# Two biases of a graph network's layers: from GpSimd additions to one-row TensorE products

## The chip, the cores and the metric

The kernel runs on one core of a Trainium2 chip. The metric is the device time of one execution in microseconds, from the first to the last instruction with what lies around it.

## What is computed

The reference takes 50000 nodes of 256 features and 12500 random links, each used in both directions, with a loop at each node. Four layers follow each other, each with a residual and a layer norm:

```
edge_index = jnp.stack([src, dst])
x = _layernorm(x + _L0_gnn_ref(x, edge_index, ...))   # two hops of means, two products, prelu
x = _layernorm(x + _L1_gnn_ref(x, src, dst, ...))     # 8 heads: sent = x@W_s + b_s, received = x@W_r + b_r
x = _layernorm(x + _L2_gnn_ref(x, edge_index, ...))   # 4 heads, then out = (agg + bias) @ Wp + bp
x = _layernorm(x + _L3_gnn_ref(x, edge_index, ...))   # 4 heads, relu, unit norm
return x
```

The message bias is `b_s` of the second layer. It sits in every message; since the weights of a node's messages sum to 1, it reaches the output of the layer as one row added to every node. The projection bias is `bias @ Wp + bp` of the third layer, also one row for all nodes.

## The kernel before

Nodes that take part in a link are sorted into 50 groups of 4 x 128 rows (a group is a tile of 128 partitions x 4 chunks x 256 features). All other nodes have only their own loop and go through a dense path in 49 background tiles of the same size. Seven passes run over the 50 groups. Passes 0 to 3 carry the hops of the first layer (pass 3 ends it, with its norm), pass 4 is the second layer, pass 5 the third, pass 6 the fourth. In pass 3 and 4 the group's rows after the norm are x1 and x2. They are stored to memory as the residual for the next layer, and also transposed and multiplied with the next layer's weights into a table from which the next pass gathers.

The order of work on each engine is fixed when the program is built. `schedule` lists every part of the work with a length in microseconds, its predecessors and a rank; `Plan.run` then places parts one after the other, the earliest possible start first, and the lower rank where starts lie within 0.1 us of each other. Link parts have the number of their group as rank, the dense tiles come far behind them and fill gaps. Each engine then issues its parts in that order and waits on semaphores. A changed length or a removed part therefore can move any other part.

The names around the change. `res` is a ring of three buffers that hold a group's rows; `norm` (ScalarE, line 1354) scales them. `tp0`, `tp1` are the transposes on TensorE (line 965), `tab0`, `tab1` the products into the table by `half_product` (line 974), each for two chunks of 128 rows into one PSUM bank; ScalarE copies them out (line 1373). In pass 3, `r0`, `r1` are the products with `wr`, to which VectorE adds the row `br` (line 2000); `ez`, `ew`, `es` (lines 2009 to 2018 on VectorE, 2407 on GpSimd) make the score of a node with itself. The hop products (lines 1056 and 1059) form a chain: ScalarE copies row 0 of one product into the next operand (line 1316). `x1a`, `x1b` (lines 1979, 1984, 1933) add the residual and make the sums of the norm, `sqv` the squares (line 1206), `rs` on GpSimd the power (line 2390). In pass 4 GpSimd multiplies a group's own rows with their weights (line 2413). In pass 5, `tz` transposes the aggregate and `wp0`, `wp1` multiply it with `wp` (line 1178); VectorE adds the residual `xo` (line 2207).

The biases enter through `xb` on GpSimd (line 2419): after the norm and after both transposes have read the group, it adds one row to all 128 x 1024 elements of the group's `res`, in pass 3 the message bias `bs_c`, in pass 4 the projection bias `bc`. SP's store `xst` (line 2614) waits for it and writes the residual with the bias in it. Both rows are centred (their mean is taken out) in the prologue, and the unbiased table is compensated by `br`, into which the prologue adds the message bias.

Of the kernel before, what the change touches and what calls it, by code (L numbers as in the profile page):

```python
# [6 lines left out]
P = 128  # L7
# [9 lines left out]
K = 4  # L17
# [184 lines left out]
def schedule(nd, ng, raw):  # L202
# [72 lines left out]
    for p in range(7):  # L275
# [9 lines left out]
        for i in range(ng):  # L285
# [80 lines left out]
            if p == 5:  # L366
                put(("T", "tz", q), 0.6, here("Vmerge"), bank="ring", emptied=here("Stz"))
                put(("S", "tz", q), 0.58, here("Ttz") + prior("Twp1"))
                for h in range(2):
                    put(("T", f"wp{h}", q), 1.05, here("Stz"), bank="ring", emptied=here(f"Vwp{h}"))  # L370
                    put(("V", f"wp{h}", q), 0.69, here(f"Twp{h}", "Yxo") + room)
                put(("S", "sq", q), 1.75, here("Vwp0", "Vwp1") + [("V", "ss", q - 2)] * (i >= 2))
                put(("V", "ss", q), 0.2, here("Ssq") + [("G", "rs", q - 2)] * (i >= 2))
                put(("G", "rs", q), 1.05, here("Vss") + [("S", "norm", q - 2)] * (i >= 2))
                put(("S", "norm", q), 1.75, here("Grs"))
            if p in (3, 4, 5):
                if p < 5:
                    put(("G", "xb", q), 2.5, here("Ttp0", "Ttp1"))
                put(("Y", "xst", q), 0.35, here("Snorm" if p == 5 else "Gxb"), landing=3.0)
                b = ring("xl", q)  # L380
                used = {3: [("T", "r1"), ("T", "tab1")], 4: [("T", "tab1")], 5: [("T", "tab3")]}
                for c in range(2):
                    put(("T", f"tp{c}", q), 0.6, here("Snorm"), bank="ring", emptied=here(f"Stp{c}"))
                    put(("S", f"tp{c}", q), 0.58, here(f"Ttp{c}") + gone(b, used))
                b = ring("tab", q)
                parts, te = (4, "V") if p == 5 else (2, "S")
                if i == 0 and p == 4:
                    put(("G", "ones", q), 5.0, [("Y", "patch", p)])
                for k in range(parts):
                    put(("T", f"tab{k}", q), {3: 1.85, 4: 1.2, 5: 1.0}[p], here("Stp0", "Stp1"), bank="ring", emptied=here(f"{te}tab{k}"))  # L390
                    put((te, f"tab{k}", q), {3: 0.6, 4: 0.6, 5: 0.4}[p], here(f"Ttab{k}") + (here("Gones") if i == 0 and p == 4 else []) + gone(b, {3: [("Y", "tst"), ("V", "ez")], 4: [("Y", "tst")], 5: [("Y", "tst")]}))
                put(("Y", "tst", q), 0.35, here(*[f"{te}tab{k}" for k in range(parts)]), landing=3.0)
# [70 lines left out]
def build_program(nc, a, out):  # L463
# [52 lines left out]
    with ctx:  # L516
# [41 lines left out]
        nb2 = sb("nb2", [P, 2])  # L558
        bs_c = sb("bs_c", [P, FEAT])
        bc = sb("bc", [P, FEAT])  # L560
# [53 lines left out]
        with ExitStack() as tmp:  # L614
# [13 lines left out]
            b1_bc = tb("b1_bc", [P, 2, P])  # L628
            bs_raw = tb("bs_raw", [P, FEAT])
            bp_raw = tb("bp_raw", [P, FEAT])  # L630
# [24 lines left out]
            for i in range(1, bits):  # L655
# [28 lines left out]
            zeros = tb("zeros", [lanes, half * P])  # L684
            (seg, src_r, raw_r, last_r, inv_r, open_r, other_r, total_r, host_r, own_r, out_r, want_r) = (
                tb(f"row_{t}", [lanes, half, P]) for t in ("seg", "src", "raw", "last", "inv", "open", "other", "total", "host", "own", "out", "want"))

            def reused(t, s):
                return t[0:lanes, s * half * P:(s + 1) * half * P].rearrange("g (k m) -> g k m", k=half)

            pull_a, pull_b = reused(dst_f, 0), reused(dst_f, 1)
            steps_x, step_x, host_x = reused(dst_x, 0), reused(dst_x, 1), reused(src_x, 0)
            block_f = tb("block_f", [lanes, half])
# [273 lines left out]

        def half_product(eng, name, q, h, rows_t, w, width=FEAT):

            o = free_bank(eng, name, q)  # L970
            for k in (2 * h, 2 * h + 1):
                here = o[:, (k % 2) * width:(k % 2 + 1) * width]
                for c in range(2):
                    i = T.matmul(here, rows_t[:, c, k * P:(k + 1) * P], w[:, c, :], start=(c == 0), stop=(c == 1))
            i.then_inc(at("t_fill"), 1)
# [64 lines left out]
        def tensor_link(eng, part):  # L1040
# [19 lines left out]
            elif name[:3] == "up0":  # L1060
                eng.wait_ge(at("l_mean"), 2 * q + 2)
                turn_rows(eng, name, q, h, res_of(q))
            elif name[:3] == "up1":
                for c in range(2):
                    eng.wait_ge(at("s_out"), ev_no[f"up0{c}", q])
                first_product(eng, name, q, h, up_a)
            elif name[:3] == "up2":
                for f in range(2):
                    eng.wait_ge(at("v_out"), ev_no[f"up1{f}", q])
                half_product(eng, name, q, h, h_a, w2)  # L1070
            elif name[:2] == "tp":
                if p == 5:
                    eng.wait_ge(at("g_x3"), i + 1)
                else:
                    eng.wait_ge(at("l_ln"), ln_of(q) + 1)
                turn_rows(eng, name, q, h, res_of(q))
            elif name[:3] == "tab":
                for c in range(2):
                    eng.wait_ge(at("s_out"), ev_no[f"tp{c}", q])
                rows_t = xl_t[:, large["xl"].slot(q)]  # L1080
                if p == 3:
                    half_product(eng, name, q, h, rows_t, ws)
                elif p == 4:
                    half_product(eng, name, q, h, rows_t, t2w, g2.flat + 2 * heads2)
                else:
                    chunk_product(eng, name, q, h, rows_t, t3w, g3.width)
            elif name in ("r0", "r1"):
                for c in range(2):
                    eng.wait_ge(at("s_out"), ev_no[f"tp{c}", q])
                half_product(eng, name, q, h, xl_t[:, large["xl"].slot(q)], wr)  # L1090
            else:
                tensor_gat(eng, name, h, q)
# [8 lines left out]
        def tensor_gat(eng, name, h, q):  # L1101
# [68 lines left out]
            elif name == "tz":  # L1170
                eng.wait_ge(at("g_o"), j + 1)
                turn_rows(eng, name, q, 0, z[:, par, 0:K * P].rearrange("p (k f) -> p k f", k=K))
            elif name[:2] == "wp":
                eng.wait_ge(at("s_out"), ev_no["tz", q])
                o = free_bank(eng, name, q)
                for k in (2 * h, 2 * h + 1):
                    here = o[:, (k % 2) * FEAT:(k % 2 + 1) * FEAT]
                    m = T.matmul(here, zt[:, k * P:(k + 1) * P], wp[:], start=True, stop=True)
                m.then_inc(at("t_fill"), 1)
# [258 lines left out]
        def vector_prep(eng):  # L1438
# [18 lines left out]
            V.memset(awb[:], 0.0)  # L1457
            V.tensor_tensor(br[:], br[:], bs_raw[:], ALU.add)
            done(V.memset(t3b[:], 0.0))
# [32 lines left out]
            V.tensor_tensor(bc[:], bank(2)[:, 0:FEAT], bp_raw[:], ALU.add)  # L1492
            V.tensor_copy(bs_c[:], bs_raw[:])
            V.tensor_copy(wp[:], wp_raw[:])
# [31 lines left out]
            V.tensor_copy(c2[:], bank(5)[:, 0:FEAT])  # L1526
            V.memset(d_b[:], 0.0)
            V.memset(d_r[:], 1.0)
            V.memset(d_bn[:], 0.0)
# [130 lines left out]
        def vector_rows(eng, step):  # L1660
# [41 lines left out]
            elif step == "rowsc":  # L1702
# [5 lines left out]
                V.tensor_scalar(host_x, other_r[:], -1.0, 1.0, ALU.mult, ALU.add)  # L1708
                V.tensor_tensor(want_r[:], total_r[:], other_r[:], ALU.subtract)
                done(V.tensor_tensor(inv_r[:], inv_r[:], other_r[:], ALU.mult))  # L1710
# [3 lines left out]
                done(V.tensor_scalar(inv_r[:], inv_r[:], 1.0, None, ALU.add))  # L1714
                V.tensor_copy(steps_x, want_r[:])
                V.tensor_copy(tail_x[:], tail_f[:])
# [625 lines left out]
        def gpsimd_link(eng, part):  # L2342
# [65 lines left out]
            elif name == "mine":  # L2408
# [5 lines left out]
                G.tensor_copy(own_f[:, :, g1.flat:g1.ext], weight).then_inc(at("g_w"), 1)  # L2414
            elif name == "xb":

                eng.wait_ge(at("l_ln"), ln_of(q) + 1)
                eng.wait_ge(at("t_fill"), max(fill_no["tp0", q], fill_no["tp1", q]) + 1)
                G.tensor_tensor(res_of(q), res_of(q), over((bs_c if p == 3 else bc)[:], K), ALU.add).then_inc(at("l_xb"), 1)
            elif name == "out":  # L2420
# [30 lines left out]
        def sync_prep(eng):  # L2451
# [28 lines left out]
            load(a_raw[:], spread_row(a["L0_gnn_a"], 1))  # L2480
            load(bs_raw[:], spread_row(a["L1_gnn_b_s"].rearrange(hk_row), FEAT))
            load(br[:], spread_row(a["L1_gnn_b_r"].rearrange(hk_row), FEAT))
# [40 lines left out]
        def sync_link(eng, part):  # L2523
# [85 lines left out]
            elif name == "xst":  # L2609
                if p == 5:  # L2610
                    eng.wait_ge(at("g_x3"), i + 1)
                else:
                    eng.wait_ge(at("l_xb"), q - stop_a + 1)
                eng.dma_start(slot_rows({3: x1_t, 4: x2_t, 5: x3_t}[p], i), res_of(q)).then_inc(res_landed(q)[0], 16)
# [48 lines left out]
```

## Time and profile before

| | |
|---|---|
| time, median of 3 runs | 5700.24 us (5695.51 to 5706.94) |
| the profiled execution | 5707.27 us, span 5704.8 us |
| TensorE, matmul | 4337.5 us busy, 76% |
| TensorE, weight load | 3184.7 us, 56% |
| VectorE | 3875.7 us, 68% |
| ScalarE | 3044.6 us, 53% |
| GpSimd | 3439.0 us, 60% |
| mean granted clock of TensorE | 0.825 of full speed |

### The profile page before, as it was taken

The page shows a single profiled execution, that of the slowest core. Times are in us where ns is not written, and L with a number is a line of the kernel's source. Part 1 is how long each engine was busy: PE and PEld are TensorE (multiplying, and loading weights), DVE is VectorE, ACT ScalarE, POOL GpSimd, SP SyncE. Part 2 cuts the span into 40 slices and gives each one's busy share as a digit, 9 for nine tenths or more (in the row PEclk, how much of TensorE's full clock was granted, in tenths as well). Part 3 has the DMA queues.
Part 4 walks back from the last instruction along what each step waited for, and adds up shares of the span by engine and source line. Part 5 has one row for each costly group of instructions (what it writes and reads, how often), then busy time and mean ns, then how long its engine had stood idle before and what let it go on. Part 6 is the DMA issues. An engine that isn't in the chain of part 4 may idle for free. (4 is left out here: it accounts for less than half of the span.)

```text
span 5704.8 us, 78807 instructions
## 1 busy us (share of the span) xinstructions
PE 4337.5 (76%) x19370; PEld 3184.7 (56%) x19370; DVE 3875.7 (68%) x10667; ACT 3044.6 (53%) x8955; POOL 3439.0 (60%) x2982
## 2 busy tenths in 40 slices
PE   0344348899999988888888889888889988555654
PEld 0111125567667666667666666676677777444443
DVE  8522213345677778788777787778778787588886
ACT  0133234455799866666555555555555556356555
POOL 2577777753477776666646666666544334377775
PEclk9555569999999999999998888888899998655555
DMA  1578644443467655455434444544344444355453
GB/s 40 157 261 258 206 134 133 132 140 118 140 216 224 206 177 185 170 180 172 166 124 153 161 158 158 163 156 151 107 155 159 151 152 151 120 157 157 149 158 96
DMA packets 360218, 905.76 MB, mean 159 GB/s; under 512 B 69943, under 2 KB 144159, under 8 KB 359770
## 3 DMA queue, kind: packets, MB, share of 16 engines
q1 hardware_dynamic: 249578, 626.47, 32.0%
q0 software_dynamic: 110192, 274.25, 16.5%
q8 instruction: 166, 2.72, 0.2%
q14 instruction: 282, 2.31, 0.1%
HBM read 565.74 MB, written 340.13 MB: 159 GB/s over the span
## 5 line engine op out<-in xcount | busy, mean ns | idle before, releaser
L1059 PE MATMUL psum<-got,sf 128*128 128x256 f32 x1600 | 626.2, 479 | 468.9 <-ACT got L1316 421.0
L2310 POOL DMA_INDIRECT got<-tab,end_i x600 | 712.1, 1187 | 367.2 <-PE psum L1168 198.9
L2310 POOL DMA_INDIRECT got<-hop,end_i x600 | 632.8, 1055 | 378.6 <-issue 168.4
L1168 PE MATMUL psum<-got,sf 128*128 128x264 f32 (+2 forms) x1200 | 479.6, 490 | 366.0 <-DVE got L2035 279.1
L1059 PEld LDWEIGHTS psum<-got,sf 128*128 128x128 f32 x1600 | 318.1, 225 | 729.6 <-DMA got<-in_x,src_i 292.2
L1961 DVE TENSOR_TENSOR res<-psum,own 128x512 f32<-128x512 f32 x300 | 206.6, 689 | 517.9 <-DMA own<-in_x,own_i 228.0
L1316 ACT COPY got<-psum 1x256 f32<-1x256 f32 x796 | 280.7, 353 | 462.1 <-PE psum L1059 308.1
L1168 PEld LDWEIGHTS psum<-got,sf 128*128 128x128 f32 x1200 | 240.1, 242 | 486.3 <-DVE got L2035 337.9
L1302 ACT CAST sf<-s 128x512 f32<-128x512 uint8 x350 | 215.0, 615 | 439.8 <-DVE s L1950 211.7
L1206 ACT ACTIVATE squares<-res,l_sv 128x256 f32<-128x256 f32 x600 | 297.2, 496 | 243.6 <-DVE l_sv L1936 228.2
L1354 ACT ACTIVATE res<-res,l_mo 128x256 f32<-128x256 f32 x600 | 310.6, 588 | 131.1 <-DVE l_mo L1924 130.7
L1320 ACT ACTIVATE res<-res,invc 128x256 f32<-128x256 f32 x600 | 270.9, 498 | 117.5 <-DVE res L1961 116.8
L965 PE MATMUL psum<-ident,res 128*128 128x128 f32 x1600 | 236.0, 295 | 82.7 <-ACT res L1354 33.2
L1194 ACT COPY xl_t<-psum 128x512 f32<-128x512 f32 x400 | 216.0, 584 | 132.3 <-PE psum L965 131.4
L2338 POOL DMA_INDIRECT out<-hd,didx x196 | 208.7, 1065 | 117.0 <-ACT hd L1267 60.6
L2423 POOL DMA_INDIRECT out<-res,out_i x200 | 206.5, 1033 | 118.3 <-ACT res L1354 62.2
L965 PEld LDWEIGHTS psum<-ident,res 128*128 128x128 f32 x1600 | 197.6, 152 | 143.3 <-ACT res L1354 46.2
L2310 POOL DMA_INDIRECT x_in<-in_x,didx x196 | 210.1, 1072 | 103.3 <-issue 56.0
L2390 POOL TENSOR_TENSOR l_mo<-l_mo,power 128x4 f32<-128x4 f32 x150 | 169.3, 1129 | 154.2 <-DVE l_mo L1992 152.2
L2310 POOL DMA_INDIRECT own<-in_x,own_i x200 | 207.0, 1035 | 61.0 <-issue 60.1
L2310 POOL DMA_INDIRECT got<-in_x,src_i x200 | 201.8, 1009 | 61.5 <-issue 60.7
L2310 POOL DMA_INDIRECT ends<-ctab,src_i x200 | 199.3, 996 | 61.0 <-issue 59.7
(508 smaller groups left out, 12859.4 us busy)
## 6 DMA issues: line engine op xcount, KB each, us to landing
own<-hop SPq DMA_DIRECT2D x150, 512.0 KB
x_t<-res SPq DMA_DIRECT2D x150, 512.0 KB, 2.8
xo<-x_t SPq DMA_DIRECT2D x150, 512.0 KB, 3.8
hop<-res SPq DMA_DIRECT2D x100, 512.0 KB, 4.2
tab<-tab SPq DMA_DIRECT2D x50, 536.0 KB
own<-tab SPq DMA_DIRECT2D x50, 536.0 KB
r_t<-rec_b SPq DMA_DIRECT2D x50, 528.0 KB, 2.8
rec_b<-r_t SPq DMA_DIRECT2D x50, 528.0 KB, 3.7
```

The lines of the kernel that those rows point to most:

```text
L965: i = T.transpose(o[:, k * P:(k + 1) * P], src[:, k, c * P:(c + 1) * P], ident[:])
L1059: T.matmul(o, sf_of(q)[:, k * P:(k + 1) * P], got_of(q)[:, k * FEAT:(k + 1) * FEAT], start=(p < 3), stop=True).then_inc(at("l_agg"), 1)
L1168: T.matmul(bank(3 + k % 2)[:, 0:g.ext], sf_[:, k * P:(k + 1) * P], got_of(q)[:, k * g.width:k * g.width + g.ext], start=True, stop=True).t ...
L1194: S.copy(dst, filled_bank(eng, name, q)[:, 0:dst.shape[1]]).then_inc(at("s_out"), 1)
L1206: i = S.activation(squares[:, k, :], src[:, k, :], ACT.Square, bias=bias, scale=scale, accum_out=acc[:, k:k + 1])
L1302: S.copy(sf_of(q), s8_of(q)[:, 0:ROWS]).then_inc(at("l_sf"), 1)
L1316: S.copy(got_of(to)[0:1, c * FEAT:(c + 1) * FEAT], bank(3 + h // 2)[0:1, (h % 2) * FEAT:(h % 2 + 1) * FEAT]).then_inc(at("l_carry"), 1)
L1320: m = S.mul(res_of(q)[:, k, :], res_of(q)[:, k, :], invc[:, k, i:i + 1])
L1354: m = S.activation(res_of(q)[:, k, :], res_of(q)[:, k, :], ACT.Identity, bias=l_mo[:, par, 7, k:k + 1], scale=l_mo[:, par, 6, k:k + 1])
L1961: V.tensor_tensor(res_of(q)[:, two, :], bank(3 + h).rearrange("p (k f) -> p k f", k=2), by_chunk(own_of(q), FEAT)[:, two, :], ALU.add).the ...
L2310: eng.indirect_dma_start(out=dst, out_offset=None, in_=table, in_offset=bass.IndirectOffsetOnAxis(ap=idx, axis=0), bounds_check=rows_ - 1, ...
L2338: eng.indirect_dma_start(out=out, out_offset=bass.IndirectOffsetOnAxis(ap=didx[:, K * d + k:K * d + k + 1], axis=0), in_=hd[:, d % 3, k, : ...
```

## The change

`xb` is dropped. The store of x1 and x2 waits for the norm alone. In pass 3 the message bias enters the table: for each chunk a product of a row of ones (`one_row`, 1 x 128) with the bias row (1 x 256) opens the accumulation in PSUM, and the two products with `ws` add to it; the prologue no longer adds the bias to `br`. In pass 5 the same is done ahead of the product with `wp`, with row 0 of `bc`. The lengths of these parts in the plan grow by 0.43 us for a half. `bs` is now kept through the kernel, `bs_c` only through the prologue, and two rows of the prologue (`out_r`, `want_r`) use the storage of `flag`.

```diff
                 for h in range(2):
-                    put(("T", f"wp{h}", q), 1.05, here("Stz"), bank="ring", emptied=here(f"Vwp{h}"))
+                    put(("T", f"wp{h}", q), 1.48, here("Stz"), bank="ring", emptied=here(f"Vwp{h}"))
...
             if p in (3, 4, 5):
-                if p < 5:
-                    put(("G", "xb", q), 2.5, here("Ttp0", "Ttp1"))
-                put(("Y", "xst", q), 0.35, here("Snorm" if p == 5 else "Gxb"), landing=3.0)
+                put(("Y", "xst", q), 0.35, here("Snorm"), landing=3.0)
...
-                    put(("T", f"tab{k}", q), {3: 1.85, 4: 1.2, 5: 1.0}[p], here("Stp0", "Stp1"), bank="ring", emptied=here(f"{te}tab{k}"))
+                    put(("T", f"tab{k}", q), {3: 2.28, 4: 1.2, 5: 1.0}[p], here("Stp0", "Stp1"), bank="ring", emptied=here(f"{te}tab{k}"))
...
-        bs_c = sb("bs_c", [P, FEAT])
+        bs = sb("bs", [P, FEAT])
+        one_row = sb("one_row", [1, P])
...
-        def half_product(eng, name, q, h, rows_t, w, width=FEAT):
+        def half_product(eng, name, q, h, rows_t, w, width=FEAT, bias=None):
             o = free_bank(eng, name, q)
             for k in (2 * h, 2 * h + 1):
                 here = o[:, (k % 2) * width:(k % 2 + 1) * width]
+                if bias is not None:
+                    T.matmul(here, one_row[:], bias[0:1, :], start=True, stop=False)
                 for c in range(2):
-                    i = T.matmul(here, rows_t[:, c, k * P:(k + 1) * P], w[:, c, :], start=(c == 0), stop=(c == 1))
+                    i = T.matmul(here, rows_t[:, c, k * P:(k + 1) * P], w[:, c, :], start=(c == 0 and bias is None), stop=(c == 1))
...
-                    half_product(eng, name, q, h, rows_t, ws)
+                    half_product(eng, name, q, h, rows_t, ws, bias=bs)
...
-                    m = T.matmul(here, zt[:, k * P:(k + 1) * P], wp[:], start=True, stop=True)
+                    T.matmul(here, one_row[:], bc[0:1, :], start=True, stop=False)
+                    m = T.matmul(here, zt[:, k * P:(k + 1) * P], wp[:], start=False, stop=True)
...
-            V.tensor_tensor(br[:], br[:], bs_raw[:], ALU.add)
...
+            V.memset(one_row[:], 1.0)
...
-            elif name == "xb":
-
-                eng.wait_ge(at("l_ln"), ln_of(q) + 1)
-                eng.wait_ge(at("t_fill"), max(fill_no["tp0", q], fill_no["tp1", q]) + 1)
-                G.tensor_tensor(res_of(q), res_of(q), over((bs_c if p == 3 else bc)[:], K), ALU.add).then_inc(at("l_xb"), 1)
...
-                    eng.wait_ge(at("l_xb"), q - stop_a + 1)
+                    eng.wait_ge(at("l_ln"), ln_of(q) + 1)
```

## Rows read from the trace of the kernel before

**Rows 1.** Busy us by stage: PE, PEld, DVE, ACT, POOL, then clock, DMA share, GB/s.
```profile
1500.00:2000.00 500.00, 477.91 (x2052) 350.98 (x2051) 364.59 (x1059) 448.34 (x1456) 377.52 (x364) 0.99 0.67 214
2000.00:2976.00 976.00, 839.70 (x3693) 665.20 (x3692) 780.94 (x1640) 602.89 (x1673) 606.91 (x424) 0.94 0.49 169
...
3074.00:4055.00 981.00, 865.12 (x4679) 654.81 (x4680) 770.25 (x2232) 518.59 (x1453) 592.93 (x412) 0.86 0.46 153
4055.00:4550.00 495.00, 443.65 (x2459) 362.15 (x2457) 393.76 (x1364) 259.94 (x790) 212.28 (x199) 0.94 0.47 151
4550.00:4960.00 410.00, 325.85 (x1686) 269.94 (x1684) 285.40 (x1035) 197.28 (x617) 150.23 (x140) 0.84 0.43 141
4960.00:5704.00 744.00, 425.00 (x1504) 294.59 (x1504) 597.49 (x1815) 425.63 (x1512) 542.86 (x478) 0.51 0.46 143
```

**Rows 2.** Waits of TensorE, 2000 to 2976 us: total us, times, longest us.
```profile
PE psum L1056 <- ACT got L1316: 38.9, 19, 5.3
PE psum L1059 <- ACT got L1316: 34.6, 21, 4.8
PE psum L965 <- ACT res L1354: 30.4, 20, 4.7
```

**Rows 3.** Waits of ScalarE, 2000 to 2976 us.
```profile
ACT squares L1206 <- DVE l_sv L1936: 120.2, 41, 7.6
ACT tab L1373 <- PE psum L974: 88.1, 51, 3.4
```

**Rows 4.** Waits of TensorE, 3074 to 4055 us.
```profile
PE psum L1168 <- DVE got L2034: 82.3, 38, 5.3
```

**Rows 5.** Groups by shape: count, busy us, mean ns, idle before and releasers.
```profile
L2419 POOL TENSOR_TENSOR res<-res,bs_c 128x1024 f32<-128x1024 f32 x50 | 128.9, 2577 | 74.4 <-PE psum L965 70.2 <-ACT res L1354 3.8
L2419 POOL TENSOR_TENSOR res<-res,bc 128x1024 f32<-128x1024 f32 x50 | 128.2, 2563 | 132.8 <-PE psum L965 132.7
```

**Rows 6.** Line 2419 by itself: the list of who waited for it.
```profile
who waited for it (us, times):
busy tenths in 40 slices 0000000000000011111110111111000000000000
```

**Rows 7.** Waits of SP's queue, 2000 to 2976 us, then 3074 to 4055 us.
```profile
SPq L2614 <- POOL res L2419: 122.4, 27, 9.5
...
SPq L2614 <- POOL res L2419: 177.2, 46, 25.3
```

**Rows 8.** Timeline of pass 3: start us, duration us, engine, line.
```profile
2156.51 2.35 POOL L2419 TENSOR_TENSOR res<-res,bs_c 128x1024 f32<-128x1024 f32 x1 [0.25 <-PE psum L965]
...
2157.13 1.78 DVE L2018 SCALAR_TENSOR_TENSOR rec_b<-rec_b,ab,hostc 128x32 f32<-128x32 f32 x1
```

**Rows 9.** Two lines by themselves: shortest, median and longest ns, first and last start.
```profile
L1933 DVE SCALAR_TENSOR_TENSOR res<-res,xo x400: 412/420/5475, 1990.2 to 4036.1; 128x256 f32<-128x256 f32 x134
...
L2018 DVE SCALAR_TENSOR_TENSOR rec_b<-rec_b,ab,hostc x50: 250/252/2329, 2032.0 to 2990.9; 128x32 f32<-128x32 f32 x50
```

**Rows 10.** Timeline of pass 3: two half products, eight records each.
```profile
2506.72 1.89 PE L974 MATMUL psum<-ws,xl_t 128*128 128x256 f32 x8
...
2508.44 1.89 PE L974 MATMUL psum<-wr,xl_t 128*128 128x256 f32 x8
```

**Rows 11.** Timeline of pass 4: products of 16 columns, 8 and 128 rows.
```profile
3519.57 0.39 PE L1157 MATMUL psum<-ident,lgt 8*128 8x16 f32 x2
3519.89 0.40 PE L1156 MATMUL psum<-rec_b,sm 128*128 128x16 f32 x2
```

**Rows 12.** Groups by shape, VectorE, 2000 to 2976 us.
```profile
L1933 DVE SCALAR_TENSOR_TENSOR res<-res,xo 128x256 f32<-128x256 f32 x192 | 134.1, 752 | 1.7
...
L2018 DVE SCALAR_TENSOR_TENSOR rec_b<-rec_b,ab,hostc 128x32 f32<-128x32 f32 x48 | 22.5, 470 | 1.7
```

**Rows 13.** Groups by shape: GpSimd's other large operations in passes 3 and 4.
```profile
L2413 POOL TENSOR_TENSOR own<-own,pp 128x1024 f32<-128x1024 f32 x50 | 113.3, 2266 | 83.8 <-ACT pp L1390 83.7
...
L2407 POOL TENSOR_TENSOR z<-z,aw 128x1024 f32<-128x1024 f32 x34 | 84.2, 2476 | 62.5 <-DVE z L2012 62.3
```

More of the change, by code:

```diff
@@ L628, in build_program @@
             b1_bc = tb("b1_bc", [P, 2, P])
-            bs_raw = tb("bs_raw", [P, FEAT])
+            bs_c = tb("bs_c", [P, FEAT])
             bp_raw = tb("bp_raw", [P, FEAT])
@@ L684, in build_program @@
             zeros = tb("zeros", [lanes, half * P])
-            (seg, src_r, raw_r, last_r, inv_r, open_r, other_r, total_r, host_r, own_r, out_r, want_r) = (
-                tb(f"row_{t}", [lanes, half, P]) for t in ("seg", "src", "raw", "last", "inv", "open", "other", "total", "host", "own", "out", "want"))
+            (seg, src_r, raw_r, last_r, inv_r, open_r, other_r, total_r, host_r, own_r) = (
+                tb(f"row_{t}", [lanes, half, P]) for t in ("seg", "src", "raw", "last", "inv", "open", "other", "total", "host", "own"))
             def reused(t, s):
@@ L691, in build_program @@
             pull_a, pull_b = reused(dst_f, 0), reused(dst_f, 1)
+            out_r, want_r = reused(flag[:, 2, :], 0), reused(flag[:, 2, :], 1)
             steps_x, step_x, host_x = reused(dst_x, 0), reused(dst_x, 1), reused(src_x, 0)
@@ L1492, in vector_prep @@
             V.tensor_tensor(bc[:], bank(2)[:, 0:FEAT], bp_raw[:], ALU.add)
-            V.tensor_copy(bs_c[:], bs_raw[:])
+            V.tensor_copy(bs_c[:], bs[:])
             V.tensor_copy(wp[:], wp_raw[:])
@@ L1708, in vector_rows @@
                 V.tensor_scalar(host_x, other_r[:], -1.0, 1.0, ALU.mult, ALU.add)
-                V.tensor_tensor(want_r[:], total_r[:], other_r[:], ALU.subtract)
+                V.tensor_tensor(want_r, total_r[:], other_r[:], ALU.subtract)
                 done(V.tensor_tensor(inv_r[:], inv_r[:], other_r[:], ALU.mult))
@@ L1714, in vector_rows @@
                 done(V.tensor_scalar(inv_r[:], inv_r[:], 1.0, None, ALU.add))
-                V.tensor_copy(steps_x, want_r[:])
+                V.tensor_copy(steps_x, want_r)
                 V.tensor_copy(tail_x[:], tail_f[:])
@@ L2480, in sync_prep @@
             load(a_raw[:], spread_row(a["L0_gnn_a"], 1))
-            load(bs_raw[:], spread_row(a["L1_gnn_b_s"].rearrange(hk_row), FEAT))
+            load(bs[:], spread_row(a["L1_gnn_b_s"].rearrange(hk_row), FEAT))
             load(br[:], spread_row(a["L1_gnn_b_r"].rearrange(hk_row), FEAT))
```

## The prediction, made before the changed kernel ran

> **What bounds the kernel now.** I read the busy times by stage first [rows 1]. The passes 3, 4 and 5 (the second, third and fourth layer's link tiles, 50 groups each) fill 2000 to 2976, 3074 to 4055 and 4055 to 4960 us; pass 6 is the tail. Between 2000 and 4960 TensorE is the busiest engine: 839.70 us of 976, 865.12 of 981, 443.65 of 495, 325.85 of 410. VectorE comes next (780.94 of 976), GpSimd has 606.91 of 976. Before them, at 1500 to 2000 us, TensorE reached 477.91 of 500 at a granted clock of 0.99, so 95% can be had; in pass 3 it stands at 86%. Neither TensorE nor VectorE is full, each follows an order that was fixed when the program was built, and the time is TensorE's busy time plus its idle time. That idle time is 136 us in pass 3, 116 in pass 4 and 51 + 84 in pass 5.
>
> Next I asked for whom TensorE waits. In pass 3 it is ScalarE: 38.9 + 34.6 us for the copies that carry a row from one hop product to the next, 30.4 us for the norm [rows 2]. ScalarE in its turn stands 120.2 us before the squares of the norm, for the sums that VectorE makes in x1b, and the carry copies queue behind that; it also waits 88.1 us for the products that the change lengthens [rows 3]. In pass 4 the largest wait of TensorE is 82.3 us for a row that VectorE scales (line 2034) [rows 4].
>
> Then the operation that goes. It runs 50 + 50 times, 128.9 + 128.2 us, with 74.4 + 132.8 us of idle GpSimd before it [rows 5]. No compute engine waits for it (the list under "who waited" is empty) [rows 6]. Only SP does: its store of x1 or x2 waits 122.4 us in pass 3 and 177.2 us in pass 4 for it [rows 7]. So the addition itself isn't on the path. But VectorE and GpSimd get in each other's way: at 2156.51 us the addition begins, and a VectorE instruction begun at 2157.13 takes 1.78 us and ends with it, at about 2158.9 [rows 8]; that line takes 0.252 us at its median [rows 9].
>
> **The change part by part.**
>
> *What TensorE gets.* Four one-row products for each group in pass 3 (two for each of the halves tab0 and tab1) and four in pass 5 (two each for wp0 and wp1): 200 + 200. A float32 product is two records in the trace. Eight records of 256 columns follow each other 1.72 us apart (2506.72 to 2508.44), so a product is 0.43 us [rows 10]. The trace has no product with one row of weights and 256 columns. From above, 0.43 us is what a full product of as many columns costs at full clock, 0.86 at the half level. From below, products of 16 columns with 8 and with 128 rows of weights take 0.39 and 0.40 us for two records and follow each other by 0.32 us: fewer rows make no difference there, and 0.32 us is the least [rows 11]. I take 0.43, since the columns are the same as in [rows 10] and rows don't seem to count. The Trainium skill, "TensorE: Matmul & The Clock Gate", section "Why this matters for your kernels", says that a single product with 32 rows of contraction takes as long as one with 128, which speaks against paying with one-row products; by it the price would be the whole 0.43 us, and [rows 11] agree at 16 columns. The sum: 200 x 0.43 = 86 us for each of the two passes, 91 us at their granted clock of 0.94 (64 to 172 us by the bounds). The plan adds 0.43 us for two such products, half of this, so the fixed order expects TensorE earlier than it will come.
>
> *Who waits for that.* ScalarE's copies of tab0 and tab1 come 0.86 us later each; behind them on ScalarE stand the carry copies for which TensorE waits [rows 2, 3]. In pass 5 it is VectorE's addition after wp.
>
> *What GpSimd loses.* 257 us of work and up to 207 us of standing still [rows 5]. Behind it in GpSimd's order stand gathers, the power for the norm, the product with the weights and the background tiles' transfers, all of which can go earlier. No gather stands among the waits of TensorE that I read [rows 2], so I count this at nothing; what hides it is that gathers are issued groups ahead. Without that cover the 207 us of standing still would be what is in question.
>
> *What VectorE gets back.* In pass 3, line 1933 takes 134.1 us for 192 pieces whose median is 0.420 us (80.6 us), and line 2018 22.5 us for 48 of 0.252 us (12.1 us) [rows 9, 12]: 64 us lost in these two groups alone. GpSimd has two large operations for each group there, the one removed and the product at line 2407, at 2.58 and 2.48 us a piece [rows 5, 13], so at least half of the loss is the removed one's; other groups lose some too. I take 55 us, with 0 and 104 us (all waits of [rows 2]) as ends. It is worth what TensorE's idle time falls, because the blocked instructions are x1b's, ahead of the squares, ahead of the carry copies [rows 3].
>
> *SP.* The store needs only the norm now. It is issued an addition (2.58 us) and a transpose earlier, and the loads queued behind it on SP with it [rows 5, 7]. A buffer of the ring is needed again only three groups later and loads are fetched ahead, so I count nothing; a loss is excluded, since no wait is added. The prologue loses one small addition and gains one small memset: nothing.
>
> *The sum, on the profiled execution (5707.27 us, span 5704.8, 2.5 us around it):*
> - Pass 3: +91 from TensorE, -55 of its idle time: +36 (ends -13 and +91).
> - Pass 4: no product is added. The 82.3 us wait for VectorE [rows 4] falls. There the addition (2.56 us) shares GpSimd with the product at line 2413 (2.27 us) [rows 5, 13], so about half of what they block is its own. I take a little under half, -35 (ends -82 and 0).
> - Pass 5: +91. The idle 51 + 84 us take up 30, and background tiles that slip behind 4960 us, where TensorE is busy 425 of 744 us at a clock of 0.51 [rows 1], take about 25: +36 (ends 0 and +91).
>
> Together +37 us (ends -95 and +182): 5744 us. The median of the runs shown, 5700.24, lies 7 us below the profiled execution, so I predict 5737, rounded 5735 us. With the low price of 0.32 us it would be about 45 us less, 5690.
>
> **The rivals.**
>
> *Faster: VectorE sets the pace.* If the blocked VectorE instructions are what the fixed order ends on, their relief counts in full and the added products go into TensorE's idle time. For it: TensorE's waits in pass 3 go back to VectorE [rows 2, 3], and 95% was reached before [rows 1]. Against it: 91 us into 136 us of idle time leaves 5%, no more than the best stage has. Price: pass 3 -13, pass 4 -70, pass 5 +25: -58, so about 5642 us. It decides once TensorE's idle time in pass 3 falls below 45 us. The Trainium skill, "SBUF — State Buffer", section "Who interferes with whom", has a VectorE instruction with two inputs in SBUF blocked for the whole of a GpSimd instruction that reads SBUF; the pair in [rows 8] agrees. By it the time handed back could be more than the two groups that I counted, up to the 257 us of the addition, and this rival gains.
>
> *Slower by more: TensorE pays in full.* The idle time has other causes (the carry chain from hop to hop, ScalarE's own queue, now 0.86 us later for each half), so it stays: +182, 5882 us. It decides if the waits of [rows 2] keep their 104 us. For it: the plan is laid out for half of the price. Against it: the relief of VectorE is seen in [rows 8].
>
> *No change.* No compute engine waits for the addition [rows 6], so taking it away gives nothing by itself, and if gain and loss in passes 3 to 5 happen to balance, the time stays at 5700.
>
> *The change doesn't do what it says:* not possible for the additions, which are gone; that the products are cheap (0.32) is counted above.
>
> **How the numbers follow.** The forecast has a chance of 0.40, VectorE's pace 0.35, TensorE paying in full 0.10, no change 0.15. A measurement of this kernel tells about 0.2% (11 us) from no change. Faster 0.35, within 0.2% 0.15, slower 0.40 + 0.10 = 0.50. The likeliest case alone reaches from 5712 to 5790; both signs are open, so the range runs from 5640 (most of the faster rival) to 5820, which leaves out the far end of each side.
>
> **What would show it.** After: no large GpSimd operation at the old line 2419; 800 one-row records in 0.21 us steps (0.16 would mean the low price). Line 1933's total in pass 3 falls from 134.1 towards 100 us. TensorE's busy time between 2000 and 4960 us rises by about 180 us and its idle time in pass 3 falls from 136 to about 80 us. Pass 4 is shorter by some 35 us, passes 3 and 5 longer by 36 each. The prediction is wrong if pass 3 gets shorter (VectorE set the pace), if TensorE's waits stay (it pays in full), or if the whole order of background tiles moves so far that the passes can't be compared, since the planner lays out everything anew.

## The result, and the profile after

The changed kernel takes 5935.62 us (median of 8 runs, 5922.02 to 5950.56) against 5712.84 us (8 runs of the kernel before on the same chip): 1.0396 times as long, interval 1.0377 to 1.0414. The forecast was 5735 us with a range up to 5820. The direction was the likelier of the two, the size was not: the time lies 116 us above the upper end. The stages below are those of the profiled executions, 5952.84 and 5707.27 us, which lie 246 us apart where the medians lie 223.

The page of the profile after has this line of busy times. TensorE has 410 us more matmul time than before (4337.5), VectorE 127 us less, GpSimd 256 us less, which is the removed addition [rows 5].

```profile
PE 4747.3 (80%) x20170; PEld 3355.9 (56%) x20170; DVE 3748.8 (63%) x10667; ACT 3048.1 (51%) x8955; POOL 3183.0 (53%) x2882
```

To compare the passes I cut both traces at the same events instead of at round times: pass 4 begins where ScalarE comes to its first copy of a `zq` product (the copy itself starts up to 3 us later), pass 5 with its first product with `l_ss`, pass 6 with its first relu of `res`. Busy time by stage of the kernel before, columns as in [rows 1]:

```profile
2000.00:3017.80 1017.80, 875.66 (x3855) 693.78 (x3854) 808.73 (x1709) 624.08 (x1742) 629.43 (x442) 0.94 0.49 169
3017.80:4121.70 1103.90, 964.31 (x5197) 727.63 (x5196) 866.19 (x2544) 588.29 (x1664) 677.44 (x489) 0.86 0.46 150
4121.70:4947.30 825.60, 706.26 (x3839) 584.71 (x3837) 617.48 (x2181) 412.19 (x1259) 311.06 (x290) 0.90 0.46 149
```

The same view of the kernel after:

```profile
2000.00:3095.80 1095.80, 1015.52 (x4215) 725.70 (x4214) 712.93 (x1669) 617.20 (x1715) 496.72 (x390) 0.96 0.46 158
3095.80:4123.30 1027.50, 954.26 (x5269) 728.97 (x5268) 829.84 (x2598) 596.96 (x1701) 552.26 (x440) 0.90 0.50 160
4123.30:5194.90 1071.60, 983.79 (x4203) 722.85 (x4201) 622.87 (x2165) 411.87 (x1244) 313.62 (x290) 0.78 0.35 115
```

Pass 3 is 78 us longer, pass 4 is 76 us shorter, pass 5 is 246 us longer, the tail is the same (757.5 and 755.7 us). Three things are to be read here. TensorE's idle time (stage minus PE) in pass 3 fell from 142 to 80 us, so something was given back. Pass 4, where only the addition went, is the gain by itself. And pass 5 has 278 us more matmul time, where 91 were expected, at a granted clock of 0.78 instead of 0.90.

The waits of the kernel after, as in [rows 2, 3] (2000 to 2976 us), and the last line as in [rows 4] (pass 4):

```profile
PE psum L1058 <- ACT got L1319: 23.0, 16, 3.5
PE psum L1061 <- ACT got L1319: 20.8, 15, 2.9
...
ACT tab L1376 <- PE psum L976: 238.5, 86, 5.7
...
ACT squares L1209 <- DVE l_sv L1939: 54.1, 20, 4.6
...
PE psum L1170 <- DVE got L2037: 35.9, 27, 4.8
```

The waits of [rows 2, 3, 4] that go back to VectorE got shorter: the squares wait 54.1 us instead of 120.2, TensorE 43.8 us for the carry copies instead of 73.5, in the whole of pass 4 35.9 us instead of the 82.3 us of [rows 4] (86.3 over the whole pass before). What grew is the wait for the products of the table: 238.5 us instead of 88.1. TensorE has become the one that others wait for.

Now the products themselves. The timeline of TensorE after, one chunk and the next of a half product in pass 3, then the four chunks of `wp` of one group in pass 5:

```profile
2509.92 0.69 PE L974 MATMUL psum<-bs,one_row 1*128 1x256 f32 x2
2510.54 1.13 PE L976 MATMUL psum<-ws,xl_t 128*128 128x256 f32 x4
2511.60 0.69 PE L974 MATMUL psum<-bs,one_row 1*128 1x256 f32 x2
...
4306.82 0.69 PE L1180 MATMUL psum<-bc,one_row 1*128 1x256 f32 x2
4307.45 0.70 PE L1181 MATMUL psum<-wp,lgt 128*128 128x256 f32 x2
4308.08 0.69 PE L1180 MATMUL psum<-bc,one_row 1*128 1x256 f32 x2
4308.70 0.70 PE L1181 MATMUL psum<-wp,lgt 128*128 128x256 f32 x2
4309.33 0.69 PE L1180 MATMUL psum<-bc,one_row 1*128 1x256 f32 x2
4309.95 1.01 PE L1181 MATMUL psum<-wp,lgt 128*128 128x256 f32 x2
4310.89 1.22 PE L1180 MATMUL psum<-bc,one_row 1*128 1x256 f32 x2
4312.04 1.22 PE L1181 MATMUL psum<-wp,lgt 128*128 128x256 f32 x2
```

A chunk in pass 3 takes 2511.60 - 2509.92 = 1.68 us. Its four records with `ws` alone took 0.86 us before (half of the 1.72 us in [rows 10]), so the one-row product costs 0.82 us, not 0.43. Two records that should follow each other by 0.43 us take 0.62 us, the one-row pair as well as the pair with `wp` behind it. In the third chunk of pass 5 the clock goes from its full to its half level without a pause of the engine before it; from there one step is 1.15 us. The weight loads show where the time lies (timeline of weight loads, kernel after):

```profile
2509.92 0.29 PEld L974 LDWEIGHTS psum<-bs,one_row 1*128 1x128 f32 x2 [0.33 <-ACT squares L1246]
2510.54 0.73 PEld L976 LDWEIGHTS psum<-ws,xl_t 128*128 128x128 f32 x4 [0.33 <-issue]
2511.60 0.29 PEld L974 LDWEIGHTS psum<-bs,one_row 1*128 1x128 f32 x2 [0.33 <-issue]
```

In the second and third line the number of rows changes: the load begins with its own product's record and no earlier, after 0.33 us in which nothing was loaded and which no other engine released. This is what the experiments were to test: the theory was that weights of another height aren't loaded beside the product before them, so that each change of height costs about 0.2 us (0.82 - 0.43, over two changes; the step to the new height and the one behind it take 0.31 us each instead of 0.215), and that this, not the one row's own columns, is the price.

### The profile page after: what moved, and what is told of

Its sections match the earlier page's. It is cut to its first block and busy times, and to the rows that moved or that the text cites. A ratio compares the mean times of both kernels' runs of the same rounds, so it can differ in the third digit from the quotient of the medians.

```text
span 5950.7 us, 80215 instructions
## 1 busy us (share of the span) xinstructions
PE 4747.3 (80%) x20170; PEld 3355.9 (56%) x20170; DVE 3748.8 (63%) x10667; ACT 3048.1 (51%) x8955; POOL 3183.0 (53%) x2882
## 5 line engine op out<-in xcount | busy, mean ns | idle before, releaser
L2398 POOL TENSOR_TENSOR l_ss<-l_ss,power 128x4 f32<-128x4 f32 x50 | 57.9, 1158 | 503.7 <-DVE l_ss L2215 503.5
L1401 ACT ACTIVATE rec_b<-res 128x256 f32<-128x256 f32 x200 | 80.6, 404 | 348.0 <-DVE res L2210 347.9
L976 PE MATMUL psum<-ws,xl_t 128*128 128x256 f32 x800 | 240.1, 425 | 0.0
```

## The experiments

All edits are to the changed kernel. Ratios are against the kernel before, run on the same chip. The passes are cut as above; the kernel before has 1017.8, 1103.9 and 825.6 us.

| run | time, us | ratio (interval) | pass 3 | pass 4 | pass 5 | clock in pass 5 |
|---|---|---|---|---|---|---|
| after | 5935.62 | 1.0396 (1.0377 to 1.0414) | 1095.8 | 1027.5 | 1071.6 | 0.78 |
| pass3_only | 5792.76 | 1.0143 (1.0126 to 1.0159) | 1099.9 | 1112.3 | 827.4 | 0.88 |
| pass5_only | 5892.03 | 1.0299 (1.0264 to 1.0333) | 1026.4 | 1022.1 | 1089.7 | 0.77 |
| full_height | 5683.78 | 0.9951 (0.9934 to 0.9967) | 1022.3 | 1023.2 | 887.0 | 0.91 |
| no_bias | 5590.96 | 0.9797 (0.9780 to 0.9813) | 976.4 | 1015.6 | 839.9 | 0.85 |
| half_the_switches | 5809.43 | 1.0186 (1.0160 to 1.0211) | 1059.1 | 1020.9 | 970.5 | 0.84 |
| rows_97 | 5683.18 | 0.9955 (0.9940 to 0.9969) | 1018.6 | 1023.1 | 887.4 | 0.92 |
| rows_32 | 5886.67 | 1.0301 (1.0271 to 1.0331) | 1100.0 | 1024.6 | 1006.7 | 0.85 |
| three_bf16_rows | 5602.48 | 0.9821 (0.9795 to 0.9847) | 989.6 | 1024.1 | 829.8 | 0.91 |
| write_only_cover | 5601.13 | 0.9806 (0.9785 to 0.9828) | 966.9 | 1051.0 | 826.0 | 0.91 |
| one_row_true_plan | 5943.54 | 1.0413 (1.0370 to 1.0456) | 1101.7 | 1041.0 | 1043.6 | 0.76 |
| full_height_true_plan | 5761.22 | 1.0093 (1.0066 to 1.0120) | 1056.3 | 1053.0 | 894.7 | 0.89 |

### One half of the change alone

`pass3_only` keeps the addition of `bc` in pass 4 and the plain `wp`; `pass5_only` keeps the addition of `bs_c` in pass 3 and the plain `ws`.

> The message bias enters by one-row products in pass 3, the projection bias by GpSimd's addition in pass 4 as before. Theory A (a one-row product costs about 0.83 us, since the weights of one row and of 128 rows can't be loaded beside each other's products): pass 3 about 75 us longer than before, passes 4 and 5 as before, 5770 to 5800 us. Theory B (the products cost their 0.43 us, but the plan is laid out anew and badly, above all in pass 5): no more than 40 us over before, 5700 to 5750 us.

> The projection bias enters by one-row products in pass 5, the message bias by GpSimd's addition in pass 3 as before. Theory A: pass 4 about 70 us shorter (no addition), pass 5 about 245 us longer, the granted clock in pass 5 under 0.85 as in the changed kernel, 5860 to 5900 us. Theory B: pass 5 depends on the whole plan, and with another plan it is longer by some 90 us alone, 5720 to 5790 us.

Each half loses alone, 82 and 181 us against the kernel before in their batch (5711.07). Where an addition goes without a product, the pass gets shorter (pass 4 of pass5_only: 1022.1 instead of 1103.9). Where a one-row product comes, it gets longer, by 82 us in pass 3 and 264 in pass 5. The two halves add up to 263 us, the whole change to 223: the sum is 40 us too much, so they aren't quite independent.

### The same product with 128 rows

```diff
-        one_row = sb("one_row", [1, P])
+        one_row = sb("one_row", [P, P])
-                    T.matmul(here, one_row[:], bias[0:1, :], start=True, stop=False)
+                    T.matmul(here, one_row[:], bias[:], start=True, stop=False)
-            V.memset(one_row[:], 1.0)
+            V.memset(one_row[:], 1.0 / P)
```

(and the same for `bc`: all 128 rows of the bias tiles are alike, so 128 rows of 1/128 give the same sum)

> The changed kernel with the same order and the same products, but with 128 rows of weights (each 1/128) against the bias row repeated in all 128 partitions, so that no product has one row of weights. Theory A: records follow each other by 0.215 us again, some 160 us of TensorE time go at full clock, and the clock in pass 5 comes back over 0.88: 5700 to 5780 us. Theory B (the plan): TensorE's order is the same, so the time stays at 5880 us or more. A third theory (the clock falls because of columns of products that do little): the steps are 0.215 us at full clock, but pass 5 stays under 0.85.

This is the run that decides. The order on each engine is the same as in the changed kernel, as many records, as many columns, and the time falls by 252 us to 5683.78, 0.5% below the kernel before and 16 us below what was expected of the theory of the changes. Its timeline and its weight loads in pass 3, then its `wp` in pass 5:

```profile
2498.98 0.59 PE L974 MATMUL psum<-bs,one_row 128*128 128x256 f32 x2
2499.41 1.03 PE L976 MATMUL psum<-ws,xl_t 128*128 128x256 f32 x4
2500.27 0.59 PE L974 MATMUL psum<-bs,one_row 128*128 128x256 f32 x2
...
4300.20 0.59 PE L1181 MATMUL psum<-wp,lgt 128*128 128x256 f32 x2
4300.64 0.59 PE L1180 MATMUL psum<-bc,one_row 128*128 128x256 f32 x2
4301.07 0.59 PE L1181 MATMUL psum<-wp,lgt 128*128 128x256 f32 x2
```

```profile
2498.76 0.41 PEld L974 LDWEIGHTS psum<-bs,one_row 128*128 128x128 f32 x2
2499.20 0.84 PEld L976 LDWEIGHTS psum<-ws,xl_t 128*128 128x128 f32 x4
2500.06 0.41 PEld L974 LDWEIGHTS psum<-bs,one_row 128*128 128x128 f32 x2
```

A chunk takes 1.29 us, so the product costs the 0.43 us that I had put down. Its weights are loaded from 2498.76 on, 0.22 us ahead of its record, with no gap. Between the two kernels lie 1.68 - 1.29 = 0.39 us for a chunk of pass 3; over 200 chunks that is 78 us, and pass 3 differs by 73.5. In pass 5 a chunk takes 1.26 us (4306.82 to 4308.08) instead of 0.87 (4300.20 to 4301.07): again 78 us at full clock, but the pass differs by 184.6. The rest, some 105 us, goes with the clock (0.78 and 0.91), which came back over 0.88 as that theory had it.

### No bias at all

Both products are left out, and the lengths in the plan are the old ones.

> Left out of the computation: both biases; neither the additions on GpSimd nor the products on TensorE are there, and the plan has the old lengths. It prices what the removal of the additions alone is worth. Theory A: pass 4 some 70 us and pass 3 some 20 to 55 us shorter than before, 5580 to 5630 us. Theory C (nothing waits for the additions, as the empty list of waiting engines says): 5690 to 5730 us.

The additions, gone with nothing in their place, are worth 120 us (5711.07 to 5590.96), though with another order of the work. They were not free, though no compute engine waited for them [rows 6]. By stage:

```profile
2000.00:2976.40 976.40, 882.28 (x4005) 706.80 (x4005) 750.66 (x1784) 648.26 (x1834) 509.62 (x407) 0.97 0.51 180
2976.40:3992.00 1015.60, 945.52 (x5272) 723.74 (x5271) 831.01 (x2598) 596.28 (x1702) 552.80 (x440) 0.91 0.50 162
3992.00:4831.90 839.90, 694.95 (x3628) 581.87 (x3626) 586.02 (x2064) 381.81 (x1136) 293.43 (x274) 0.85 0.43 144
```

Pass 3 gives back 41 us, pass 4 88 us. TensorE has 94 us of idle time left in pass 3 instead of 142. Pass 5, where no addition stood, is 14 us longer. (Some background work lies in other passes here: the record counts of TensorE differ from those of before.)

### Half as many changes of height

The bias product comes last in the even chunk of a pair and first in the odd one, so that two one-row products stand side by side; as many products, half the changes.

```diff
-                if bias is not None:
+                if bias is not None and k % 2:
                     T.matmul(here, one_row[:], bias[0:1, :], start=True, stop=False)
                 for c in range(2):
...
+                if bias is not None and k % 2 == 0:
+                    T.matmul(here, one_row[:], bias[0:1, :], start=False, stop=True)
```

> The changed kernel with as many one-row products, of the same shape, in another place: behind the data products of the even chunk and ahead of those of the odd one, so that in each half the two one-row products follow each other. TensorE goes from 128 rows to one row and back once for a half instead of twice. Theory A (each change between weights of one row and of 128 rows costs about 0.2 us): 400 changes fewer, some 80 us at full clock and up to 120 with the clock of pass 5: 5815 to 5860 us. Theory D (a product with one row of weights is slow in itself, wherever it stands): 5920 to 5950 us, as the changed kernel.

5809.43 us: of the 252 us between one row and 128 rows, 126 are back, about half (47% by the ratios), and 6 us more than the expected range allowed. The timeline shows a pair of one-row products side by side:

```profile
2101.15 0.69 PE L979 MATMUL psum<-bs,one_row 1*128 1x256 f32 x2
2101.69 0.59 PE L974 MATMUL psum<-bs,one_row 1*128 1x256 f32 x2
2102.21 1.13 PE L976 MATMUL psum<-ws,xl_t 128*128 128x256 f32 x4
```

Each of the two has a change on one side only, and takes 0.54 and 0.52 us instead of 0.62. The shape is the same, so it is the change that costs and not the one row: theory D is out.

### How many rows count as another height

`rows_97` and `rows_32` are `full_height` with 97 rows of 1/97 and 32 rows of 1/32.

> As the full-height kernel, with 97 rows of weights (each 1/97) instead of 128. Theory A1 (TensorE counts rows in blocks of 32, so 97 rows lie in the same four blocks as 128): records 0.215 us apart, 5675 to 5695 us as with 128 rows. Theory A2 (any row count other than the neighbour's keeps the weights from being loaded ahead): 5880 to 5940 us as the changed kernel.

> As the full-height kernel, with 32 rows of weights. Theory A1 and A2 both say that 32 rows against 128 can't be loaded ahead: 0.31 us between records at a change. If the clock of pass 5 falls because one row in 128 keeps TensorE too idle, 32 rows bring some of it back: 5860 to 5930 us; if it falls because of the gaps at the changes alone, the clock is as in the changed kernel: 5920 to 5950 us.

97 rows behave as 128 (5683.18 and 5683.78), 32 rows cost as one row in pass 3 (1100.0 and 1095.8). So not every difference in height counts. The two runs agree with rows that count in blocks of 32, of which 97 rows touch all four; no height between 32 and 97 was run. The Trainium skill, "TensorE: Matmul & The Clock Gate", section "Step-by-step: what each phase is for", says that weight loads are pulled ahead of products in flight where the row groups don't conflict or the load goes to the background buffer. The weight loads of `full_height` agree: they lie 0.22 us ahead. The 0.33 us gaps after a change of height show a case in which it doesn't happen.

`rows_32` also parts the clock from the step. Its pass 5 has the same changes of height, but 1006.7 us at a clock of 0.85 instead of 1071.6 at 0.78:

```profile
4124.60:5131.30 1006.70, 911.73 (x4202) 667.86 (x4200) 620.09 (x2166) 411.19 (x1245) 316.58 (x291) 0.85 0.36 122
```

### A product that costs a quarter

The bias row is split into three bf16 rows that sum to it, at rows 0, 32 and 64 of an otherwise empty 128-row operand; the ones are bf16, 128 x 128. A bf16 product is one record, not two.

```diff
-        one_row = sb("one_row", [1, P])
+        one_row = sb("one_row", [P, P], BF)
+        rows_b = sb("rows_b", [P, 2, FEAT], BF)
...
-                    T.matmul(here, one_row[:], bias[0:1, :], start=True, stop=False)
+                    T.matmul(here, one_row[:], bias, start=True, stop=False)
```

> Each bias is split in the prologue into three bfloat16 rows that add up to the float32 row, in rows 0, 32 and 64 of a 128-row operand that is zero elsewhere, and enters through one bfloat16 product with 128 rows of ones: one record of some 0.11 us instead of two of 0.215; the plan has 2.1 and 1.3 us for a half. Theory A: between the kernel without biases (5591) and the full-height one (5684), at a quarter of the difference: 5600 to 5640 us. If a change of type between neighbouring products costs as the change of rows does, 5750 us or more.

5602.48 us, 1.8% below the kernel before and 333 us below the changed one: the version that beats both. Its timeline in pass 3:

```profile
2498.80 0.27 PE L977 MATMUL psum<-rows_b,one_row 128*128 128x256 bf16 x1
2498.91 1.03 PE L979 MATMUL psum<-ws,xl_t 128*128 128x256 f32 x4
2499.77 0.27 PE L977 MATMUL psum<-rows_b,one_row 128*128 128x256 bf16 x1
```

A chunk takes 0.97 us, the product 0.11, so the change of type costs nothing that could be seen. Over both passes this is 44 us of TensorE, and the kernel is only some 12 us slower than with no bias at all.

### Why the addition cost anything

In place of the addition stand seven memsets of 128 x 256 and one of one column, with the addition's order, its place in the plan and its waits, and SP's store waits for them. They write 128 x 1793 elements of a scratch tile and read nothing. The biases are left out as in `no_bias`.

```diff
+                for t in range(7):
...
+                    eng.memset(scratch[:], 0.0).then_inc(at("l_ms"), 1)
...
+                eng.memset(scratch[:, 0:1], 0.0).then_inc(at("l_xb"), 1)
```

> Left out of the computation: both biases. The plan, the orders and the waits are those of the kernel before, but in the place of GpSimd's addition stand seven memsets of a spare 128x256 tile and one of a column, which only write and last about as long (some 2.5 us). It asks what the additions cost: theory E (they keep VectorE's instructions with two operands in SBUF from running, because they read SBUF): near the kernel without biases, 5590 to 5640 us, and line 1933's pieces in pass 3 lose half of what they lost. Theory F (they hold GpSimd, the stores behind them and the order): 5690 to 5725 us, as before.

5601.13 us, 107 us below the kernel before in its batch (5707.70) and 10 above `no_bias`. Its plan is that of the kernel before, so this gain, unlike that of `no_bias`, owes nothing to another order. GpSimd has 228 us of work there (218.4 us of memsets and 9.8 for the columns, against 257 in [rows 5]), and nearly all of what the addition cost is gone all the same. So on the whole it wasn't GpSimd's time, nor its place in the order, nor the store's wait. By pass the two kernels differ more: against `no_bias`, pass 3 is 10 us shorter, pass 4 35 us longer and pass 5 14 us shorter. In pass 4 only 53 of the 88 us are back: TensorE's wait for VectorE [rows 4] stands at 57.2 us over that pass, against 86.3 before and 33.7 in `no_bias`. Why the rest stays is open. By shape, 2000 to 2976 us, the memset kernel and below it the changed one:

```profile
L1936 DVE SCALAR_TENSOR_TENSOR res<-res,xo 128x256 f32<-128x256 f32 x192 | 97.2, 561 | 1.7
...
L2021 DVE SCALAR_TENSOR_TENSOR rec_b<-rec_b,ab,hostc 128x32 f32<-128x32 f32 x50 | 12.6, 253 | 1.8
```

```profile
L1936 DVE SCALAR_TENSOR_TENSOR res<-res,xo 128x256 f32<-128x256 f32 x180 | 95.3, 584 | 1.6
...
L2021 DVE SCALAR_TENSOR_TENSOR rec_b<-rec_b,ab,hostc 128x32 f32<-128x32 f32 x45 | 11.3, 252 | 1.6
```

The two VectorE groups of [rows 12], 752 and 470 ns a piece before, stand at 561 and 253 ns beside memsets, 584 and 252 without either. A memset is short (0.31 us), so it might only block for a shorter time. The trace speaks against this. Below is one VectorE instruction with two inputs, in the kernel before beside the addition and in the memset kernel beside four memsets:

```profile
2213.30 3.26 POOL L2419 TENSOR_TENSOR res<-res,bs_c 128x1024 f32<-128x1024 f32 x1 [3.77 <-ACT res L1354]
2214.37 3.27 DVE L2012 SCALAR_TENSOR_TENSOR z<-z 128x1024 f32<-128x1024 f32 x1
...
2156.02 1.42 POOL L2427 MEMSET scratch<- 128x256 f32 x4
2156.02 1.22 DVE L2015 SCALAR_TENSOR_TENSOR sm<-sm 128x1024 f32<-128x1024 f32 x1
```

(`z` and `sm` are the buffers of two groups.) It takes 3.27 us beside the addition and 1.22 beside the memsets, near its median in both kernels. In the memset kernel 14 of its 50 executions run beside memsets, and the longest of the 50 takes 1.23 us. It doesn't touch `res`, so the shared buffer isn't the reason either. The Trainium skill, "SBUF — State Buffer", section "Who interferes with whom", has two-input VectorE instructions contend with GpSimd instructions that read SBUF, not with those that only write it; the run agrees.

Instructions with one input in SBUF were held too. In pass 4 of the kernel before, a TENSOR_SCALAR whose median is 0.181 us takes 1.30 us and ends with the addition:

```profile
3137.09 2.84 POOL L2419 TENSOR_TENSOR res<-res,bc 128x1024 f32<-128x1024 f32 x1 [2.25 <-PE psum L965]
...
3138.66 1.30 DVE L2184 TENSOR_SCALAR den<-own 128x32 f32<-128x32 f32 x1
```

In the memset kernel the longest of this line takes 0.50 us. For these the run doesn't part a short block from none, and what share of the 107 us is theirs isn't shown.

### Was it the plan?

The plan adds 0.43 us for two products where one takes that long. Two runs give it the measured lengths: 3.5 and 2.7 us for one row, 2.7 and 1.9 us for 128 rows.

```diff
-    put(("T", f"wp{h}", q), 1.48, ...
+    put(("T", f"wp{h}", q), 2.7, ...
-    put(("T", f"tab{k}", q), {3: 2.28, ...
+    put(("T", f"tab{k}", q), {3: 3.5, ...
```

> The changed kernel with plan lengths that are near the measured ones: 3.5 us in place of 2.28 for a half of the table's product in pass 3, 2.7 in place of 1.48 in pass 5. Theory B (a part of the loss is that the plan took the products for too short): 5800 to 5880 us. Theory A alone (TensorE's time is spent whatever the order): 5910 to 5960 us.

> The full-height kernel with plan lengths of 2.7 and 1.9 us for a half, which six and four products at 0.43 us need. Theory B: 5640 to 5675 us. Theory A: 5670 to 5700 us, as the full-height kernel.

With one row it makes no difference that can be told (5943.54): the loss doesn't come from the wrong length. With 128 rows the true lengths make it slower, 5761.22 against 5683.78, which neither expectation held. All three passes get longer, though products and heights are the same. Pass 3 and 4 are 34 and 30 us longer than in `full_height`, with TensorE's idle time at 99 and 83 us instead of 87 and 74. Another length lays out another order; which step of that order costs the 77 us stays open. So an order alone can move this kernel by that much. `full_height`, `half_the_switches`, `rows_97` and `rows_32` have the plan of the changed kernel, and `write_only_cover` that of the kernel before. The other runs have plans of their own, and some of their difference can be the order's.

## Why the prediction was right or wrong

- *"So a product is 0.43 us", "rows don't seem to count".* This is the step that failed. A product of 256 columns does cost 0.43 us, with 97 or 128 rows. With one row between products of 128 it costs 0.82 us at full clock. The upper end that I had for a product, 0.86 us (172 us a pass), was close to that, but I kept it for the half clock and didn't carry it into the ends of the sum, which stop at +91 for a pass. The reading of [rows 11] was the fault: I took 8 and 128 rows in turn, 0.32 us apart, for a proof that rows don't matter. Those products alternate, so each of them changes the height, and their weight loads begin with their own records (first line below, 3519.89 us as in [rows 11]). Their 0.32 us for two records was neither a floor nor the price of either. The same trace had a row of one height throughout, eight records of 4 columns within 0.95 us (second line, pass 5), thus at most 0.24 us for two:

```profile
3519.89 0.30 PEld L1156 LDWEIGHTS psum<-rec_b,sm 128*128 128x128 f32 x2
...
4314.52 0.95 PE L1159 MATMUL psum<-fm,sm 128*128 128x4 f32 x8
```

- *The sentence on a single product of 32 rows.* The Trainium skill, "TensorE: Matmul & The Clock Gate", section "Why this matters for your kernels", has it take as long as one of 128 rows. That gave 0.43 us too, the price measured with 128 rows. It is about a product by itself, which no run here times; the loss is at the neighbours.
- *Pass 3, +36 us:* measured +78. The relief was -55 by the forecast; without bias the pass is 41 us shorter. At the assumed price (`full_height`) the pass is 4.5 us longer. The change of height is the other 73.5.
- *Pass 4, -35 us:* measured -76, near the end of -82 that I gave as the most. The mechanism was right, the size too small: I gave the addition a little under half of the wait [rows 4] and nothing else. With the addition gone that wait fell from 82.3 to 35.9 us, more than half, and the clock rose from 0.86 to 0.90.
- *Pass 5, +36 us (0 to +91):* measured +246. At the assumed price it is +61. The rest is the change of height (78 us at full clock) and the clock, which I had left at 0.94 to 0.84.
- *The sum.* With the price that I assumed the kernel takes 5683.78 us, not 5735: on that alone the forecast was 51 us too high. At the assumed price the kernel would thus have been faster than before (0.9951), so that the forecast of a slower kernel came true by the very price that it missed, which is luck. This other miss lies in both remaining terms. The relief was 120 us by `no_bias`, where passes 3 and 4 had 55 + 35. The 400 products at 0.43 us cost 93 us from `no_bias` to `full_height`, where passes 3 and 5 had 91 + 36. (The orders differ, so the shares are rough.) Both misses together made the error, of opposite signs, and the change of height was five times the other.
- *VectorE against GpSimd* [rows 8] was right, and for instructions with two inputs it is shown that the addition held them because it reads. *"I count this at nothing"* for GpSimd's and SP's earlier work holds to within 10 us for the whole kernel (`no_bias` and `write_only_cover`), not for each pass: pass 4 differs by 35 us.
- *What would show it:* records came in 0.31 us steps, where I had named 0.21 or 0.16. Line 1933's total fell from 134.1 to 95.3 us for 180 pieces, as expected. TensorE's idle time in pass 3 fell to 80 us, as expected; a part of that is luck, as products of twice the price leave less to wait for (87 us in `full_height`, 94 in `no_bias`). TensorE's busy time rose by 410 us over the whole execution, where I had named 180. Of the signs of being wrong that I named, neither a shorter pass 3 nor unchanged waits came; none was for a higher price of the product.
- *The rival "TensorE pays in full"* gave 5882 us, the nearest number, but by another mechanism: it had TensorE's idle time stay, and that fell by 62 us in pass 3.

## What to carry to other kernels

What a small product costs on TensorE depends on its neighbours. Between products of 128 rows, an operand of one row is cheaper as 128 rows (here 0.43 us instead of 0.82), and cheaper still as a few bf16 rows of a 128-row operand (0.11 us), when the constant can be split so. And look at what a GpSimd operation reads: an addition that no compute engine waits for cost some 110 us here because VectorE instructions with two inputs in SBUF, and some with one, stood still beside it.

## What the runs showed of the hardware

- A change between 1 or 32 rows and 128 rows costs some 0.2 us at full clock (float32, 256 columns): the two steps at it take 0.31 us from record to record instead of 0.215. Weights of a like height are loaded 0.22 us ahead, of another height not at all, with 0.33 us of no load before them. 97 rows beside 128 cost as 128 do.
- While GpSimd's addition ran, a VectorE instruction with two inputs in SBUF took 3.27 us instead of 1.22, and a TENSOR_SCALAR with one took 1.30 instead of 0.18. Beside four memsets the first took its 1.22 us.
- With the order of the instructions the same, the granted clock in pass 5 went with the height of the bias product: 0.78 with 1 row, 0.85 with 32, 0.92 with 97, 0.91 with 128. The timeline shows it fall amid products that follow each other without a pause (4309.95 us). What decides it isn't shown: `no_bias`, without these products, also stood at 0.85.
